# The first batch's projection chain: values, squares and three evictions on ScalarE, two elementwise steps on GpSimd

## The chip, the cores and the metric

The kernel runs on one core of a Trainium2 chip. Five engines work from their own instruction queues and meet at semaphores: TensorE (PE; PEld is its weight load), VectorE (DVE), ScalarE (ACT), GpSimd (POOL) and SyncE (SP), which issues most of the DMAs. Data lies in SBUF (128 partitions); products of TensorE land in eight PSUM banks, `pb[:, i, :]`, and other engines copy them out ("evictions"). The metric is the device time of one execution, in microseconds; lower is better.

## What is computed

Two transformer layers over x of shape (2, 1024, 128): 2 batches of 1024 tokens, 128 channels. Layer 0 is a recurrent mixing step and a routed mixture of experts; layer 1 is attention with a hash mask and a dense mixture of eight experts. Each of the four parts is added to its input and normalized. The change lies where the second part's sum is normalized and the attention of layer 1 is prepared:

```python
x = _layernorm(x + moe)                    # end of layer 0
qk = x @ qk_w.T + qk_b                     # queries and keys are the same
v = x @ v_w.T + v_b
# 16 heads of 8 channels
norms = norm(qkh); max_norm = max over the tokens of norms
xk = qkh * (0.75 / max_norm); nk2 = sum(xk * xk)
hq = concat(qkh / norms, 0, 0) @ hash_a >= 0
hk = concat(xk, 0.5 - nk2, 0.5 - nk2 * nk2) @ hash_a >= 0
scores = qkh @ qkh.T / sqrt(8) + where(hq == hk, 0, -10000)
ctx = softmax(scores) @ vh
```

The sign of a query's hash needs only q . a (a: the first eight weights); a key's hash needs the scales s and s * s of its head, which hang on the longest token of a batch.

## The kernel before

The program is two blocks with a barrier between them: `layer0_rest` and `layer1`. Within a block each engine runs the list of calls that is written under `@block.<engine>`, strictly in order, so the order of calls is the schedule. Tokens are worked in four chunks of 512 (`TPC` = 4 tiles of 128 tokens); a batch is two chunks (`CPB`). Chunks 0 and 1, the first batch, are projected at the end of `layer0_rest`, as a chain that hardly anything else runs beside; chunks 2 and 3 are projected during the attention of the first batch, in `layer1`.

The steps of the chain, by the functions of `project`:

- `collect` (L1435) adds the two returned expert rows per token to `moe`; `stats` (L1439 to L1444) takes mean and variance; `rsqrt` on GpSimd (L1410) the inverse root; `norm` (L1450) writes the normalized rows.
- `turn_x` transposes a chunk on TensorE (L1568), `take_x` copies it out on ScalarE (L1426), `qkv` multiplies it by both weights (L1577), two tiles at a time ("a pair"), into one bank: q and v of a tile side by side. From the second chunk on it waits until the pair two before has been taken.
- `take_qkv` (L1467) adds the biases on VectorE, eight instructions of 128 elements per chunk, four for q and four for v.
- `norms` squares q (L1481) and sums each head's eight squares (L1482). The products of q and the hash weights are made by `hash_terms` on GpSimd (L1415) for chunk 0 and by `hash_terms_here` on VectorE (L1476) for chunk 1; `hashes` (L1486) sums them.
- `longest_tokens` (L1493), a transpose on TensorE (L1582) and `longest_heads` (L1499 to L1502) find each head's longest token and the scales; `hash_root` on GpSimd (L1420) takes a root of a 16x1 column; `scales` (L1508) puts three columns on diagonals ("the diagonals"), TensorE spreads them to all partitions (L1586), `take_scales` (L1513 to L1518) copies them out.
- `bits_first` (L1525 to L1529) makes the bits of the queries and the terms of the keys, `bits_last` (L1534 to L1540) the bits of the keys; `counts` (L1592) and `lift` (L1546 to L1553) treat heads in which all bits agree.

`sides` lays out what the attention multiplies: `first_k`, `last_k`, `first_q`, `last_q` write the rows `ks`, `qs` and the values `va` of the first four heads; `turn_k` and `turn_q` transpose them on TensorE (L1733); `take_k` and `take_q` (L1729, L1725) evict `kT` and `qT`. Only then does the barrier open.

In `attend` the first batch's attention makes scores (L2198), exponentials on ScalarE (L2005) and products with the values (L2204). Beside it VectorE runs the second batch's projection and bits, and splits the weights of the last part (L2048, L2051).

Of the kernel before, what the change touches and what calls it, by code (L numbers as in the profile page):

```python
# [1203 lines left out]
def layer0_rest(nc, g, a, pj, pr):  # L1204

    with ExitStack() as ctx:
# [16 lines left out]
        def _(pool):  # L1223
# [19 lines left out]
        def _(dve):  # L1243
# [13 lines left out]
            pj.collect(dve, 1)  # L1257
            pj.stats(dve, 1)
            pj.norm(dve, 0)
# [21 lines left out]
            for half in range(T // CH):  # L1281
                pr.take_k(dve, 0, half, pb[:, 2 * half + 1, :])
            for half in range(T // CH):
                pr.take_q(dve, 0, half, pb[:, 2 * half, :])

        @block.tensor
        def _(pe):
# [29 lines left out]
def project(nc, g, a, ctx):  # L1317
# [65 lines left out]

    def of_chunk(buf, c):
# [77 lines left out]
    def take_qkv(dve, c, pair, ps):  # L1462
        b, t0 = c // CPB, (c % CPB) * TPC + 2 * pair
        dve.wait_ge(qkv_ready, 2 * c + pair + 1)
        for i in range(2):
# [8 lines left out]
    def hash_terms_here(dve, c):  # L1474
        weights = bcast[:, 2 * C:2 * C + DH].rearrange("p (g n d) -> p g n d", g=1, n=1)
        nc.vector.tensor_tensor(of_chunk(hashed, c), of_chunk(g.q, c), weights.broadcast_to([P, HG, TPC * HPG, DH]),  # L1476
                                ALU.mult).then_inc(hashed_ready, 1)

    def norms(dve, c):
        sq = squares(c).rearrange("p (g n d) -> p g n d", g=HG, d=DH)  # L1480
        link(dve)(nc.vector.tensor_tensor(sq, of_chunk(g.q, c), of_chunk(g.q, c), ALU.mult))  # L1481
# [1471 lines left out]
```

## Time and profile before

| | us |
|---|---|
| median of three runs | 774.47 |
| lowest, highest | 770.88, 774.96 |
| profiled execution | 773.4 |
| its span | 771.6 |
| busy: TensorE, VectorE, ScalarE, GpSimd | 669.4, 532.5, 524.9, 119.2 |

The profile is of one execution, taken by the hardware. The page gives the busy time of each engine and a strip of 40 slices of 19.3 us each; slices 12 to 14 (about 212 to 270 us) are those in which TensorE falls to 0, 6 and 5 tenths and its granted clock (PEclk, in tenths of 2.4 GHz) to 5 or 6. The timeline lists instructions of one engine in order of time: start, duration, line, output and inputs, shapes, how many were merged into the row, and in brackets how long the engine had been idle and what released it. Neighbouring VectorE instructions that need not wait for each other overlap, so the step from one start to the next is shorter than the duration. The ends of TensorE's instructions are modelled. All times in the rows are counted from the start of the span.

### The profile page before, as it was taken

How to read it: one execution, taken by the hardware profiler on the slowest of the kernel's cores; microseconds unless marked ns; L12 is line 12 of the kernel's file. 1: busy time of each engine (PE TensorE's matmuls, PEld its weight loads, DVE VectorE, ACT ScalarE, POOL GpSimd, SP SyncE). 2: the span in 40 equal slices, each digit the busy share in tenths (PEclk: the TensorE clock that was granted, in tenths of full speed). 3: DMA queues.
4: the chain of work that ended last, by engine and by line, in shares of the span. 5: the costliest groups of instructions: out<-in, count | busy, mean ns of one | idle time of the engine just before them, and what ended most of it. 6: DMA issues, size and time to landing. Idle time of an engine off the chain costs nothing.

```text
span 771.6 us, 12437 instructions
## 1 busy us (share of the span) xinstructions
PE 669.4 (87%) x4283; PEld 310.6 (40%) x4283; DVE 532.5 (69%) x1153; ACT 524.9 (68%) x813; POOL 119.2 (15%) x137
## 2 busy tenths in 40 slices
PE   5787867989904599888969999999999999999996
PEld 2455654766603333323223333333333334444442
DVE  3999777778827844566456777666676677776775
ACT  5765435778700399999958778778779876556553
POOL 2533214771641100000000000000000000000000
PEclk9999878999956599999989999999999999999999
DMA  7900000122140211111100000000000000000000
GB/s 227 287 1 1 0 9 25 50 69 67 46 128 8 82 41 43 42 42 47 37 5 1 1 1 2 1 0 1 1 1 14 2 1 1 0 15 1 0 14 15
DMA packets 34614, 25.65 MB, mean 33 GB/s; under 512 B 2245, under 2 KB 30456, under 8 KB 34552
## 3 DMA queue, kind: packets, MB, share of 16 engines
q1 hardware_dynamic: 32760, 21.10, 9.4%
q0 software_dynamic: 1792, 3.74, 1.5%
q8 instruction: 36, 0.59, 0.3%
q14 instruction: 26, 0.21, 0.1%
HBM read 16.27 MB, written 8.57 MB: 32 GB/s over the span
## 4 chain that ended last, share of the span: by engine, by line
PE 50%; issue 7%; ACT 6%; DVE 3%; POOLq 0%; POOL 0%; DVEq 0%; ACTq 0%
PE pb L2686 18%; PE pb L2204 12%; PE pb L2706 9%; PE pb L2198 6%; ACT ex_scores L2005 6%; PE pb L1733 2%; PE pb L2186 1%; PE pb L1577 1%; DVE w1l L2051 0%; PE pb L2561 0%; DVE x L2044 0%; DVE w1h L2048 0%; PE pb L1568 0%; DVE ks L1620 0%; PE pb L2695 0%
## 5 line engine op out<-in xcount | busy, mean ns | idle before, releaser
L2005 ACT ACTIVATE ex_scores<-pb 128x1024 f32<-128x1024 f32 x256 | 244.2, 1037 | 41.4 <-PE pb L2198 40.1
L2204 PE MATMUL pb<-ex_scores,va 128*32 128x512 f32 x1024 | 138.7, 615 | 0.0
L2686 PE MATMUL pb<-xh,w1h 128*128 128x512 f16 x256 | 97.1, 379 | 0.1
L2686 PE MATMUL pb<-xl,w1h 128*128 128x512 f16 x256 | 97.0, 379 | 0.0
L2686 PE MATMUL pb<-xh,w1l 128*128 128x512 f16 x256 | 97.0, 379 | 0.0
L2651 DVE TENSOR_TENSOR fd_hl<-ex_scores,fd_hh 128x512 f16<-128x512 f32 x128 | 87.2, 681 | 0.1
L2639 DVE SCALAR_TENSOR_TENSOR ex_scores<-ex_scores,pb 128x512 f32<-128x512 f32 x63 | 43.3, 688 | 59.2 <-ACT ex_scores L2608 58.9
L2198 PE MATMUL pb<-qT,kT 32*128 32x512 f32 x512 | 66.6, 509 | 16.9 <-ACT ex_scores L2005 11.5
L2614 ACT ACTIVATE fd_hh<-ex_scores 128x512 f16<-128x512 f32 x128 | 79.7, 623 | 1.1 <-DVE ex_scores L2634 1.1
L2602 ACT ACTIVATE ex_scores<-pb 128x512 f32<-128x512 f32 x65 | 38.8, 597 | 51.1 <-PE pb L2686 50.9
L2634 DVE SCALAR_TENSOR_TENSOR ex_scores<-pb,ex_scores 128x512 f32<-128x512 f32 x65 | 44.9, 691 | 34.5 <-PE pb L2686 26.9
L2608 ACT ACTIVATE ex_scores<-pb 128x512 f32<-128x512 f32 x63 | 37.7, 598 | 42.5 <-PE pb L2686 42.4
L2198 PEld LDWEIGHTS pb<-qT,kT 32*128 32x128 f32 x512 | 25.1, 186 | 78.4 <-ACT ex_scores L2005 46.0
L2706 PE MATMUL pb<-fd_hh,w1h 128*128 128x512 f16 x128 | 48.9, 382 | 0.2
L1129 ACT ACTIVATE h<-pb,cols 128x512 f32<-128x512 f32 x56 | 40.5, 723 | 12.2 <-DVE hl L1153 5.4
L2706 PE MATMUL pb<-fd_hl,w1h 128*128 128x512 f16 x128 | 48.5, 379 | 0.0
L2706 PE MATMUL pb<-fd_hh,w1l 128*128 128x512 f16 x128 | 48.5, 379 | 0.0
L2644 DVE SCALAR_TENSOR_TENSOR ex_scores<-pb,ex_scores 128x512 f32<-128x512 f32 x63 | 43.6, 692 | 6.1 <-DVE ex_scores L2639 0.4
L1153 DVE TENSOR_TENSOR hl<-h,hh 128x512 f16<-128x512 f32 x56 | 37.2, 692 | 12.6 <-ACT hh L1130 12.1
L1083 PE MATMUL pb<-w0h,hh 128*128 128x128 f16 x224 | 39.6, 223 | 3.7 <-DVE hl L1153 2.1
L1130 ACT ACTIVATE hh<-pb,cols 128x512 f16<-128x512 f32 x56 | 40.7, 727 | 0.0
L2583 POOL TENSOR_TENSOR fd_rs<-fd_vare,minus_half 128x4 f32<-128x4 f32 x4 | 4.1, 1013 | 236.4 <-DVE fd_vare L2547 236.4
(350 smaller groups left out, 1136.4 us busy)
## 6 DMA issues: line engine op xcount, KB each, us to landing
raw<-in_L_ffn_w_dram SPq DMA_DIRECT2D x16, 256.0 KB, 6.0
returned_rows<-upto SPq DMA_DIRECT2D x1, 2112.0 KB
at_raw<-in_L_ffn_Wg_dram SPq DMA_DIRECT2D x8, 256.0 KB, 2.6
at_raw<-in_L_ffn_Wu_dram SPq DMA_DIRECT2D x8, 256.0 KB, 3.2
at_raw<-in_L_ffn_Wd_dram SPq DMA_DIRECT2D x8, 256.0 KB, 3.8
sent_rows<-upto SPq DMA_DIRECT2D x1, 1584.0 KB
rows_x<-in_L_attn_x_dram SPq DMA_DIRECT2D x4, 256.0 KB, 3.0
hT<-returned_rows SPq DMA_DIRECT2D x4, 256.0 KB, 3.7
```

The lines of the kernel that those rows point to most:

```text
L1129: nc.scalar.activation(h32[:, k, :], hid_bank(k), ACT.Relu, scale=1.0 / W_SCALE, bias=b1)
L1130: nc.scalar.activation(hh[:, q % 2, k, :], hid_bank(k), ACT.Relu, scale=1.0 / W_SCALE, bias=b1).then_inc(hh_ready, 1)
L2005: nc.scalar.activation(ex_of(u)[:, 2 * pair:2 * pair + 2, :], slot(n), ACT.Exp).then_inc(exp_done, 1)
L2198: nc.tensor.matmul(slot(u * PAIRS + pair)[:, i, :], kT[part, G % 2, kt * P:(kt + 1) * P], qT[part, G % 2, half * CH:(half + 1) * CH], star ...
L2204: last = nc.tensor.matmul(ps[h * AUG:(h + 1) * AUG, :], va[:, G % 2, kt, h, :], ex_of(u)[:, h, :], start=(kt == 0), stop=(kt == GT - 1))
L2614: nc.scalar.activation(hh[:, k, :], h32[:, k % 2, :], ACT.Copy).then_inc(hh_ready, 1)
L2634: nc.vector.scalar_tensor_tensor(out=h32[:, k % 2, :], in0=ps, scalar=1.0 / W_SCALE, in1=silu[:, k % 2, :], op0=ALU.mult, op1=ALU.mult).th ...
L2639: nc.vector.scalar_tensor_tensor(out=silu[:, k % 2, :], in0=silu[:, k % 2, :], scalar=1.0, in1=gate_ps, op0=ALU.add, op1=ALU.mult).then_in ...
L2644: nc.vector.scalar_tensor_tensor(out=h32[:, k % 2, :], in0=up_ps, scalar=0.5 / W_SCALE ** 2, in1=silu[:, k % 2, :], op0=ALU.mult, op1=ALU. ...
L2651: nc.vector.tensor_tensor(hl[:, k, :], h32[:, k % 2, :], hh[:, k, :], ALU.subtract).then_inc(hl_ready, 1)
L2686: last = nc.tensor.matmul(ps, lhs[:, bass.ds(e, 1), w], rhs[:, x], start=(i == 0), stop=(i == 2))
L2706: last = nc.tensor.matmul(sum_ps(c), w[:, bass.ds(e, 1), wd], h[:, k, :], start=False, stop=False, skip_group_check=True)
```

## The change

1. VectorE normalizes chunk 0 between the second sum and the statistics of chunk 1; before, both chunks' statistics came first. TensorE turns chunk 0 and multiplies its first pair before it turns chunk 1.
2. `take_qkv` of the first batch takes q alone, both tiles of a pair in one instruction of 256 elements. The values are copied from PSUM by ScalarE (`take_values`), without their bias, which GpSimd adds later (`add_bias`). ScalarE also squares q.
3. GpSimd makes the hash products of both chunks. `hashes(1)` moves ahead of `longest_heads`.
4. The bits of the queries become a call of their own, `bits_of_queries`, ahead of the diagonals. `bits_last` uses two fused multiply-adds instead of two products and two sums; the second batch uses the same function.
5. ScalarE evicts both halves of `kT` and the second half of `qT` (`take_first`). The copy of the values into `va` moves to the end (`first_values`) and waits for GpSimd's two bias adds.
6. `qkv` of chunk 1 no longer waits for earlier pairs to be taken; waits for ScalarE's copies guard the reused banks instead.

```diff
 def _(pool):
             pj.hash_terms(pool, 0)
+            pj.hash_terms(pool, 1)
             pj.hash_root(pool, 0)
+            pj.add_bias(pool, 0, pr.cleared)
+            pj.add_bias(pool, 1, pr.cleared)
...
 def _(act):
             pj.take_x(act, 1, pb[:, 1, :])
+            pj.take_values(act, 0, (pb[:, 7, :], pb[:, 0, :]))
+            pj.take_values(act, 1, (pb[:, 2, :], pb[:, 3, :]))
+            for half in range(T // CH):
+                pr.take_first(act, True, half, pb[:, 2 * half + 1, :])
+            pr.take_first(act, False, 1, pb[:, 2, :])
...
 def _(dve):
             pj.collect(dve, 1)
+            pj.norm(dve, 0)
             pj.stats(dve, 1)
-            pj.norm(dve, 0)
             pj.norm(dve, 1)
...
             pj.longest_tokens(dve, 0)
-            pj.hash_terms_here(dve, 1)
+            pj.hashes(dve, 1)
             pj.longest_heads(dve, 0, pb[:, 7, :])
-            pj.hashes(dve, 1)
+            pj.bits_of_queries(dve, 0)
             pj.scales(dve, 0)
...
             pr.last_q(dve)
-            for half in range(T // CH):
-                pr.take_k(dve, 0, half, pb[:, 2 * half + 1, :])
-            for half in range(T // CH):
-                pr.take_q(dve, 0, half, pb[:, 2 * half, :])
+            pr.first_values(dve)
+            pr.take_q(dve, 0, 0, pb[:, 0, :])
...
 def _(pe):
             pj.turn_x(pe, 0, pb[:, 6, :])
+            pj.qkv(pe, 0, 0, pb[:, 7, :])
             pj.turn_x(pe, 1, pb[:, 1, :])
-            pj.qkv(pe, 0, 0, pb[:, 7, :])
             pj.qkv(pe, 0, 1, pb[:, 0, :])
...
+    def take_values(act, c, banks):
+        b, t0 = c // CPB, (c % CPB) * TPC
+        act.wait_ge(qkv_used, 2 * (c + 1))
+        nc.scalar.activation(squares(c).rearrange("p (g n d) -> p g n d", g=HG, d=DH), of_chunk(g.q, c), ACT.Square).then_inc(xT_ready, 1)
+        for pair in range(2):
+            last = nc.scalar.activation(
+                g.v[:, b * HG:(b + 1) * HG, t0 + 2 * pair:t0 + 2 * pair + 2, :, :].rearrange("p g t h d -> p g t (h d)"),
+                banks[pair].rearrange("p (t j g n) -> p j g t n", t=2, j=2, g=HG)[:, 1, :, :, :], ACT.Copy)
+        last.then_inc(xT_ready, 1)
+
+    def add_bias(pool, c, done):
...
+        pool.wait_ge(xT_ready, scalar_steps(c, 2))
+        nc.gpsimd.tensor_tensor(part, part, bias, ALU.add).then_inc(done, 1)
...
     def bits_last(dve, b):
         go = link(dve)
+        for part in (nsq2, tmp):
+            last = nc.vector.tensor_scalar(flat(part), flat(part), -1.0, 0.5, ALU.mult, ALU.add)
+        go(last)
         for i, part in enumerate((nsq2, tmp)):
-            go(nc.vector.tensor_scalar(flat(part), flat(part), -1.0, 0.5, ALU.mult, ALU.add))
-            go(nc.vector.tensor_scalar(flat(part), flat(part), bcast[:, 2 * C + DH + i:2 * C + DH + i + 1], None, ALU.mult))
-        go(nc.vector.tensor_tensor(flat(tmp), flat(tmp), flat(nsq2), ALU.add))
-        go(nc.vector.tensor_tensor(flat(pk), flat(pk), flat(tmp), ALU.add))
+            go(nc.vector.scalar_tensor_tensor(out=flat(pk), in0=flat(part), scalar=bcast[:, 2 * C + DH + i:2 * C + DH + i + 1],
+                                              in1=flat(pk), op0=ALU.mult, op1=ALU.add))
```

Three places in the order of instructions. On GpSimd, from the inverse roots (`pj_rs`) to the barrier (the two branches), before:

```order
L1410 TENSOR_TENSOR pj_rs<-pj_vare,minus_half 128x4 x2
L1415 TENSOR_TENSOR ctx<-q,pj_bcast 128x4x128
L1420 TENSOR_TENSOR pj_colv<-pj_colv,pj_half 16x1
L1206 UNCONDITIONAL_BRANCH
L2814 UNCONDITIONAL_BRANCH
```

and after (`ctx` holds the hash products, `pj_colv` the columns of scales, `v` the values):

```order
L1425 TENSOR_TENSOR pj_rs<-pj_vare,minus_half 128x4 x2
L1430 TENSOR_TENSOR ctx<-q,pj_bcast 128x4x128 x2
L1435 TENSOR_TENSOR pj_colv<-pj_colv,pj_half 16x1
L1458 TENSOR_TENSOR v<-v,pj_bcast 128x4x128 x2
L1206 UNCONDITIONAL_BRANCH
L2868 UNCONDITIONAL_BRANCH
```

A second hash product now stands ahead of the root, and two bias adds directly behind it.

On VectorE, from the longest tokens (`pj_mx`) to the rows of the keys (`ks`), before:

```order
L1493 TENSOR_REDUCE pj_mx<-pj_nsq 128x16
L1476 TENSOR_TENSOR ctx<-q,pj_bcast 128x4x128
L1499 TENSOR_REDUCE pj_colv<-pb 16x1
L1500 TENSOR_SCALAR pj_colv<-pj_colv 16x1
L1501 RECIPROCAL pj_colv<-pj_colv 16x1
L1502 TENSOR_SCALAR pj_colv<-pj_colv 16x1
L1486 TENSOR_REDUCE pj_qa<-ctx 128x4x16
L1508 TENSOR_SCALAR pj_diag<-ident,pj_colv 16x16 x3
L1679 COPY va<-v 128x32x8
L1680 CAST ks<-q 128x32x8
L1681 COPY ks<-ks 128x32x8
L1682 TENSOR_TENSOR ks<-q,ks 128x32x8
```

and after:

```order
L1531 TENSOR_REDUCE pj_mx<-pj_nsq 128x16
L1524 TENSOR_REDUCE pj_qa<-ctx 128x4x16
L1537 TENSOR_REDUCE pj_colv<-pb 16x1
L1538 TENSOR_SCALAR pj_colv<-pj_colv 16x1
L1539 RECIPROCAL pj_colv<-pj_colv 16x1
L1540 TENSOR_SCALAR pj_colv<-pj_colv 16x1
L1563 TENSOR_SCALAR moe<-pj_qa 128x128
L1564 TENSOR_SCALAR qbit<-moe 128x128
L1546 TENSOR_SCALAR pj_diag<-ident,pj_colv 16x16 x3
L1722 CAST ks<-q 128x32x8
L1723 COPY ks<-ks 128x32x8
L1724 TENSOR_TENSOR ks<-q,ks 128x32x8
```

The hash sum stands ahead of the small steps, the query bits stand where it stood, between the last small step and the diagonals, and the copy of the values has gone.

On TensorE, from the first turn of `rows_x` to the key's count, before:

```order
L1568 MATMUL pb<-ident,rows_x 128x128 x8
L1577 MATMUL pb<-pj_w_T,x 128x256 x8
L1582 MATMUL pb<-ident,pj_mx 16x128
L1586 MATMUL pb<-pj_diag,pj_ones 128x48
L1592 MATMUL pb<-moe,pj_ones 128x128
```

and after:

```order
L1610 MATMUL pb<-ident,rows_x 128x128 x4
L1619 MATMUL pb<-pj_w_T,x 128x256 x2
L1610 MATMUL pb<-ident,rows_x 128x128 x4
L1619 MATMUL pb<-pj_w_T,x 128x256 x6
L1624 MATMUL pb<-ident,pj_mx 16x128
L1628 MATMUL pb<-pj_diag,pj_ones 128x48
```

The first pair's products stand between the two turns; the second pair still follows the turn of chunk 1.

## Rows read from the trace of the kernel before

**Rows 1.** VectorE's timeline, first batch: start, us, engine, line, operation, tiles, count, [idle, releaser].

```profile
226.75 1.42 DVE L1435 TENSOR_TENSOR moe<-moe,hT 128x512 f32<-128x512 f32 x2 [12.92 <-DMA hT<-returned_rows]
...
233.76 1.11 DVE L1450 TENSOR_SCALAR rows_x<-moe,pj_mv,pj_rs 128x128 f32<-128x128 f32 x4 [0.20 <-POOL pj_rs L1410]
238.28 0.29 DVE L1467 TENSOR_TENSOR q<-pb,pj_bcast 128x128 f32<-128x128 f32 x1 [3.41 <-PE pb L1577]
...
239.62 0.29 DVE L1467 TENSOR_TENSOR q<-pb,pj_bcast 128x128 f32<-128x128 f32 x1 [0.45 <-PE pb L1577]
...
240.54 0.69 DVE L1481 TENSOR_TENSOR moe<-q 128x512 f32<-128x512 f32 x1
...
246.00 0.37 DVE L1493 TENSOR_REDUCE pj_mx<-pj_nsq 128x16 f32<-128x128 f32 x1
...
248.42 0.50 DVE L1508 TENSOR_SCALAR pj_diag<-ident,pj_colv 16x16 f32<-16x16 f32 x3
...
249.89 0.20 DVE L1513 COPY pj_scb<-pb 128x48 f32<-128x48 f32 x1
...
252.02 0.23 DVE L1534 TENSOR_SCALAR moe<-moe 128x128 f32<-128x128 f32 x1
...
254.36 0.20 DVE L1685 COPY ks<-kbit 128x32 f32<-128x32 f32 x1
...
259.89 0.69 DVE L1725 CAST qT<-pb 128x512 fp32r<-128x512 f32 x1 [0.16 <-PE pb L1733]
260.91 1.42 DVE L1435 TENSOR_TENSOR moe<-moe,xh 128x512 f32<-128x512 f32 x2 [0.32 <-PEq L1206]
```

**Rows 2.** VectorE's timeline, second layer: the norms of chunks 2 and 3.

```profile
265.43 1.12 DVE L1450 TENSOR_SCALAR rows_x<-moe,pj_mv,pj_rs 128x128 f32<-128x128 f32 x4 [0.25 <-POOL pj_rs L1410]
...
269.19 1.12 DVE L1450 TENSOR_SCALAR rows_x<-moe,pj_mv,pj_rs 128x128 f32<-128x128 f32 x4 [1.12 <-POOL pj_rs L1410]
```

**Rows 3.** TensorE's timeline, first batch: first turn, products, turn of the queries.

```profile
233.70 1.09 PE L1568 MATMUL pb<-ident,rows_x 128*128 128x128 f32 x4 [20.87 <-DVE rows_x L1450]
...
235.90 4.58 PE L1577 MATMUL pb<-pj_w_T,x 128*128 128x256 f32 x12
...
257.89 1.97 PE L1733 MATMUL pb<-ident,qs 128*128 128x128 f32 x8 [1.25 <-DVE qs L1699]
```

**Rows 4.** ScalarE's groups by form: count | busy us, mean ns | idle before.

```profile
L1426 ACT ACTIVATE x<-pb 128x512 f32<-128x512 f32 x4 | 2.4, 600 | 26.9 <-PE pb L1568 26.9
...
L321 ACT ACTIVATE q<-q 128x512 f32<-128x512 f32 x2 | 1.1, 614 | 0.0
```

**Rows 5.** Windows: stretch, length, busy PE, PEld, DVE, ACT, POOL, PEclk, DMA share, GB/s.

```profile
239.00:240.00 1.00, 1.00 (x5) 0.66 (x4) 0.55 (x3) 0.00 (x0) 0.00 (x0) 0.79 0.00 0
...
261.00:270.00 9.00, 6.69 (x32) 2.31 (x36) 7.35 (x30) 6.40 (x7) 2.39 (x2) 0.50 0.55 177
```

**Rows 6.** GpSimd's timeline: hash products of chunks 0 and 2, root, a scan.

```profile
240.59 1.77 POOL L1415 TENSOR_TENSOR ctx<-q,pj_bcast 128x512 f32<-128x512 f32 x1 [6.94 <-DVE v L1467]
247.77 0.54 POOL L1420 TENSOR_TENSOR pj_colv<-pj_colv,pj_half 16x1 f32<-16x1 f32 x1 [5.41 <-DVE pj_colv L1502]
...
278.45 1.39 POOL L1415 TENSOR_TENSOR ctx<-q,pj_bcast 128x512 f32<-128x512 f32 x1 [9.30 <-DVE v L1467]
...
338.44 0.29 POOL L2574 TENSOR_SCALAR_AFFINE_SELECT fd_eye<-fd_eye 128x128 f16<-128x128 f16 x1
```

**Rows 7.** VectorE's timeline beside the last two of these.

```profile
278.61 1.28 DVE L1620 COPY ks<-kbit 128x32 f32<-128x32 f32 x1
...
338.17 0.58 DVE L1508 TENSOR_SCALAR pj_diag<-ident,pj_colv 16x16 f32<-16x16 f32 x3 [0.66 <-POOL pj_colv L1420]
```

**Rows 8.** The fused multiply-add elsewhere, by line: ns min/median/max, first and last start.

```profile
L1174 DVE SCALAR_TENSOR_TENSOR moe<-pb,gate_down,moe x32: 341/344/351, 133.4 to 176.7; 128x128 f32<-128x128 f32 x32
```

**Rows 9.** Timelines of TensorE and ScalarE behind the second batch's bits.

```profile
365.67 0.66 PE L2186 MATMUL pb<-ident,x 128*128 128x128 f32 x4 [1.17 <-DVE x L2044]
...
366.82 22.68 ACT L2005 ACTIVATE ex_scores<-pb 128x1024 f32<-128x1024 f32 x24 [1.12 <-PE pb L2198]
```

More of the change, by code:

```diff
@@ L1382, in project, with scalar_steps @@
     stage.large_ready = large_ready = sem("pj_large_ready")
+    def scalar_steps(c, part):
+        if part == 0:
+            return c + 1 if c < CPB else 2 * CPB + c + 1
+        return CPB + 2 * c + part
+    stage.scalar_steps = scalar_steps
     def of_chunk(buf, c):
@@ L1426, in take_x @@
         nc.scalar.activation(xT[:, c % 2, :], ps, ACT.Copy).then_inc(xT_ready, 1)
+    def take_values(act, c, banks):
[8 more added lines that the diff above has]
+    def add_bias(pool, c, done):
+        b, t0 = c // CPB, (c % CPB) * TPC
+        part = g.v[:, b * HG:(b + 1) * HG, t0:t0 + TPC, :, :].rearrange("p g t h d -> p g t (h d)")
+        bias = bcast[:, C:2 * C].rearrange("p (g o n) -> p g o n", g=HG, o=1).broadcast_to([P, HG, TPC, C // HG])
+        pool.wait_ge(xT_ready, scalar_steps(c, 2))
+        nc.gpsimd.tensor_tensor(part, part, bias, ALU.add).then_inc(done, 1)
     def link(dve):
@@ L1464, in take_qkv @@
         dve.wait_ge(qkv_ready, 2 * c + pair + 1)
+        if c < CPB:
+            nc.vector.tensor_tensor(
+                g.q[:, b * HG:(b + 1) * HG, t0:t0 + 2, :, :].rearrange("p g t h d -> p g t (h d)"),
+                ps.rearrange("p (t j g n) -> p j g t n", t=2, j=2, g=HG)[:, 0, :, :, :],
+                bcast[:, 0:C].rearrange("p (g o n) -> p g o n", g=HG, o=1).broadcast_to([P, HG, 2, C // HG]),
+                ALU.add).then_inc(qkv_used, 1)
+            dve.wait_ge(qkv_used, 2 * c + pair + 1)
+            return
         for i in range(2):
@@ L1472, in take_qkv @@
         dve.wait_ge(qkv_used, 2 * c + pair + 1)
[L1474 to L1477, printed above, removed]
     def norms(dve, c):
         sq = squares(c).rearrange("p (g n d) -> p g n d", g=HG, d=DH)
-        link(dve)(nc.vector.tensor_tensor(sq, of_chunk(g.q, c), of_chunk(g.q, c), ALU.mult))
+        if c < CPB:
+            dve.wait_ge(xT_ready, scalar_steps(c, 1))
+        else:
+            link(dve)(nc.vector.tensor_tensor(sq, of_chunk(g.q, c), of_chunk(g.q, c), ALU.mult))
         link(dve)(nc.vector.tensor_reduce(of_chunk(nsq, c), sq, AX.X, ALU.add))
@@ L1571, in qkv @@
     def qkv(pe, c, pair, ps):
-        pe.wait_ge(xT_ready, c + 1)
-        if 2 * c + pair >= 2:
+        pe.wait_ge(xT_ready, scalar_steps(c, 0))
+        if c >= CPB:
             pe.wait_ge(qkv_used, 2 * c + pair - 1)
@@ L1729, in take_k, with take_first @@
         nc.vector.tensor_copy(kT[:, G % 2, half * CH:(half + 1) * CH], ps).then_inc(kT_ready, 1)
+    def take_first(act, k, half, ps):
+        turned, dst, ready = (k_turned, kT, kT_ready) if k else (q_turned, qT, qT_ready)
+        act.wait_ge(turned, half + 1)
+        nc.scalar.activation(dst[:, 0, half * CH:(half + 1) * CH], ps, ACT.Copy).then_inc(ready, 1)
     def turn(src, half, ps, done):
@@ L2096, in second_half @@
             if G == 2:
+                pj.bits_of_queries(dve, 1)
                 pj.bits_first(dve, 1)
```

17 lines of the change are left out of this document (12 added, 5 removed).

## The prediction

> **What bounds the kernel now.** I read the slices of the page first: between 212 and 261 us TensorE, ScalarE and GpSimd are mostly idle and only VectorE is busy. Then I read the timeline of VectorE over that stretch [rows 1]. It begins with a wait of 12.92 us for returned rows and then runs as one chain, with one large gap (3.41 us for the first products), to the last eviction, which starts at 259.89. The second layer opens behind a barrier at 260.91. Whatever ends this chain earlier moves the whole second layer, as long as nothing in that layer waits for something that has not moved; its weight loads are issued behind the same barrier. The chain is some 34 us, so only part of what leaves VectorE can count.
>
> The profiled execution took 773.4 us, its span 771.6; the sum is made against 773.4. Times below are on the trace's axis.
>
> **Norm 0 ahead of statistics 1.** The second layer's chunks 2 and 3 already run in this order: their first sum starts at 260.91 [rows 1], their norms end at 266.55 and 270.31 [rows 2], 5.64 and 9.40 later. From 226.75 this gives norm ends of 232.39 and 236.15, against 233.55 and 234.87 (start of norm 1 233.76, 1.11 long [rows 1]; norm 0 ends 0.15 ahead of the turn at 233.70 [rows 3]). So chunk 0 comes 1.16 earlier and chunk 1 comes 1.28 later.
>
> **TensorE.** The turn of chunk 0 starts at 232.54, takes 1.09 [rows 3], its copy 0.60 [rows 4]: first products at 234.32. Before, the first result was added at 238.28, 2.38 after products began at 235.90 [rows 1, 3]. But now turn 1, tied to norm 1, stands ahead of the second pair: it starts at 236.30, the second pair at 237.18, and with the same 2.38 the add comes at 239.56, against 239.62 [rows 1]. The reordering alone is worth almost nothing. Chunk 1's products no longer wait for an add and follow at once; the granted clock rose near 239.4 (0.79 over that microsecond [rows 5]), so I take 241.2 for the last result; if the clock stays at 1.2 GHz until then, 242.9.
>
> **VectorE up to the longest tokens.** Eight adds of v (0.20 apart, 1.6) and two squares (0.72 each with their gaps, from 240.54 [rows 1]) leave. Eight q adds of 128 elements become four of 256; between 0.29 for 128 and 0.69 for 512 [rows 1] I take 0.42, about what two pitches cost. A wait for ScalarE's first square is added: 0.61 [rows 4] plus two hand-overs, 0.77; VectorE has nothing else then. The second square runs beside a hash reduction. So: q of chunk 0 in at 239.98; reduction to 241.44; two q adds to 242.35; hash reduction 0.69, norm reduction 0.69 and longest tokens 0.37 to 244.15. Before it was 246.37 [rows 1]: 2.2 earlier, bounds 0.5 (late clock) and 2.4.
>
> **To the scaling diagonals.** GpSimd now makes both hash products. One took 1.77 beside a VectorE product of two SBUF operands, and 1.39 elsewhere [rows 6]; the second runs from 242.4 to about 243.8 beside reductions, so it is ready in time, and GpSimd is free again before the root is asked for. The hash reduction (0.69) now stands ahead of the four small steps (0.80) instead of filling the wait for the root (0.73: 0.54 on GpSimd [rows 6], 0.19 of hand-overs); the two query-bit instructions fill it instead, 0.52 that the later bits no longer need. With diagonals of 0.50 the stretch from the longest tokens is 2.8, against 2.55: diagonals done at 246.95 instead of 248.92 [rows 1].
>
> **The bias adds on GpSimd.** They look free, since v is wanted late: 1.39 each, by the hash product of the same size [rows 6]. But both are queued directly behind the root, whose end releases the diagonals, so they start at 246.4 just as VectorE begins the diagonals, a cast and a copy. The trace shows what this does: a copy of 32 elements that started 0.16 after a GpSimd product took 1.28, ending 0.05 after that product; the same copy at 254.36, with GpSimd idle, took 0.20 [rows 1, 6, 7]. The three diagonals took 0.50 alone [rows 1] and 0.58 when a GpSimd scan started at 338.44, between the second and third of them [rows 6, 7]. So the diagonals can be held, and a GpSimd instruction can get in between two of them. GpSimd is through at about 249.1; behind its second add VectorE still has the copy and the subtraction at least, at most two diagonals and all three of the first-key instructions. The scales are then copied between 249.65 and 250.25; I take 250.1, against 249.89 before [rows 1] and 247.85 if nothing were held. The hold gives back 2.25 of the gain.
>
> From the rows alone only one hold is certain; that would leave the copy at about 249.0. The Trainium skill, "SBUF — State Buffer", section "Who interferes with whom", says that whichever starts first of a GpSimd instruction and a VectorE instruction in a two-port mode has the shared port pair for its whole length while the other blocks. By that rule both adds hold VectorE and the kernel takes 771.7; by a single hold 770.6. The trace agrees on the blocking (1.28 against 0.20).
>
> **Bits, tail, second batch.** Two query-bit instructions are out of the path (0.52; each 0.23, as the one at 252.02 [rows 1], and a gap of 0.03). The last part (252.02 to 254.36, 2.34 [rows 1]) loses two of its steps: two scalings without a wait between them 0.41 (0.15 from start to start, then 0.26), two fused steps of 0.34 [rows 8] with gaps 0.75, two thresholds 0.53: 1.69, so 0.65 less. Then the turn of the query side, 257.89, comes 0.2 - 1.17 = 0.97 earlier. The evictions of k and the copy of v were no part of the end: TensorE was turning until 259.86 [rows 3], and the last eviction waited for that; moving them brings nothing, and the copy of v fills the same wait. ScalarE's last eviction, 0.60 against 0.69, brings 0.09. The layer starts 1.06 earlier. The same shorter bits serve the second batch: there TensorE waited 1.17 for VectorE and ScalarE, which is otherwise full with exponentials, idled 1.12 [rows 9]; the 0.65 fits into that idle time and counts in full (0 to 0.65).
>
> Sum: 773.4 - 1.06 - 0.65 = 771.7. The median of the three runs, 774.47, lies 1.07 above the profiled one, and the runs span 770.88 to 774.96; I put the forecast half way up, at 772.2.
>
> **The rivals.**
> - *One hold.* The second add comes too late to catch the copy. For: VectorE's chained instructions leave little room. Against: both adds are ready, and a scan did get between two diagonals. 770.6.
> - *No hold.* GpSimd pauses after the root long enough for VectorE, or the diagonals are not stopped. For: the diagonals are short, and the scan stretched them by 0.08 only [rows 7]. Against: the copy of 1.28, and nothing that GpSimd would wait for behind the root. Then 2.04 + 1.17 + 0.09 + 0.65 = 3.95: 769.4, faster than the bound by a hair.
> - *Slower: the clock.* At the start of attention TensorE ran at 1.2 GHz from 261 to 270, and ScalarE was busy for 6.40 of 9.00 us [rows 5]; later 24 exponentials took 22.68 without a gap [rows 9]. When the clock rises depends on how TensorE was occupied before, and the change moves this. Each microsecond at the lower level costs about 0.29, so the gain of 1.7 is gone after 6 more microseconds and beyond that the kernel is slower; another 9 give 771.7 + 2.6 = 774.3. For: the products are now broken by a gap near 233.7, and the attention starts at another moment. Against: attention itself fills TensorE, and the rise may as well come earlier.
>
> **How the numbers follow.** Two holds 0.55, one hold 0.15, no hold 0.15, slower clock 0.15. The likeliest is 772.2. The low end takes in most of no hold, 768.8; the high end the clock case with the median's offset, 775.2. A measurement can tell 0.5%, 3.87 us, from no change, that is below 770.6 or above 778.3. With runs scattered by about 2 us this takes 0.15 of the forecast, a third of one hold and over half of no hold: 0.22 faster. Slower needs some 19 us more at the low level: 0.04. The rest is 0.74.
>
> **What would show it.** Right: the adds start within 0.1 of the root's end; the diagonals or the copy behind them are stretched by over 1 us; the first scales' copy lies within 0.5 of its old distance from the first sum (23.14); the layer opens about 33.1 after the first sum instead of 34.16; the second batch's idle gap of ScalarE is near 0.5. Wrong: diagonals of 0.5 in one go and a layer that opens 31 after the first sum (no hold); a second q add far from 239.6 (my TensorE order); a GpSimd hash product that the hash reduction waits for; a later rise of the clock in attention. An eviction or square on ScalarE well over 0.6 would break the sum at its start.

## The result, and the profile after

The changed kernel took 770.77 us in the median of 20 runs (767.72 to 773.00), the kernel before 773.47 in 20 runs beside it (770.24 to 776.76). The ratio of the runs is 0.9966, with an interval of 0.995 to 0.9983: some 2.6 us less. The interval is 1.3 to 3.9 us, so the gain is clear of no change, though under 0.5%. The profiled execution took 772.6 us, its span is 770.9.

One thing has to be known before two executions are compared. The first sum of the first batch lies at 223.7 to 224.9 us in some and at 226.6 to 227.8 in others, also where nothing ahead of it differs. So times of single executions say little here, and the chain is read in distances from its first sum.

VectorE's timeline of the changed kernel, first batch (columns as in [rows 1], to which these rows answer):

```profile
226.97 1.42 DVE L1467 TENSOR_TENSOR moe<-moe,hT 128x512 f32<-128x512 f32 x2 [12.66 <-DMA hT<-returned_rows]
...
231.52 1.11 DVE L1482 TENSOR_SCALAR rows_x<-moe,pj_mv,pj_rs 128x128 f32<-128x128 f32 x4 [0.29 <-POOL pj_rs L1425]
...
235.29 1.11 DVE L1482 TENSOR_SCALAR rows_x<-moe,pj_mv,pj_rs 128x128 f32<-128x128 f32 x4 [1.13 <-POOL pj_rs L1425]
237.10 0.42 DVE L1498 TENSOR_TENSOR q<-pb,pj_bcast 128x256 f32<-128x256 f32 x1 [0.70 <-PE pb L1619]
239.28 0.42 DVE L1498 TENSOR_TENSOR q<-pb,pj_bcast 128x256 f32<-128x256 f32 x1 [1.75 <-PE pb L1619]
240.47 0.69 DVE L1520 TENSOR_REDUCE pj_nsq<-moe 128x64 f32<-128x512 f32 x1 [0.77 <-ACT moe L1446]
...
243.56 0.37 DVE L1531 TENSOR_REDUCE pj_mx<-pj_nsq 128x16 f32<-128x128 f32 x1
...
245.30 0.20 DVE L1563 TENSOR_SCALAR moe<-pj_qa 128x128 f32<-128x128 f32 x1
245.54 2.98 DVE L1564 TENSOR_SCALAR qbit<-moe 128x128 f32<-128x128 f32 x1
248.56 0.50 DVE L1546 TENSOR_SCALAR pj_diag<-ident,pj_colv 16x16 f32<-16x16 f32 x3
...
249.82 0.20 DVE L1551 COPY pj_scb<-pb 128x48 f32<-128x48 f32 x1
...
251.43 0.36 DVE L1575 TENSOR_SCALAR moe<-moe 128x128 f32<-128x128 f32 x2
251.83 0.74 DVE L1578 SCALAR_TENSOR_TENSOR moe<-moe,pj_bcast 128x128 f32<-128x128 f32 x2
...
253.13 0.20 DVE L1731 COPY ks<-kbit 128x32 f32<-128x32 f32 x1
...
259.57 1.42 DVE L1467 TENSOR_TENSOR moe<-moe,xh 128x512 f32<-128x512 f32 x2 [1.06 <-PEq L1206]
```

GpSimd's timeline of the changed kernel over the same stretch (answers to [rows 6]):

```profile
239.78 1.27 POOL L1430 TENSOR_TENSOR ctx<-q,pj_bcast 128x512 f32<-128x512 f32 x1 [4.53 <-DVE q L1498]
242.15 1.27 POOL L1430 TENSOR_TENSOR ctx<-q,pj_bcast 128x512 f32<-128x512 f32 x1 [1.10 <-DVE q L1498]
245.45 0.54 POOL L1435 TENSOR_TENSOR pj_colv<-pj_colv,pj_half 16x1 f32<-16x1 f32 x1 [2.03 <-DVE pj_colv L1540]
245.97 2.47 POOL L1458 TENSOR_TENSOR v<-v,pj_bcast 128x512 f32<-128x512 f32 x2
```

The longest tokens are done 16.96 behind the first sum, against 19.62 before. Then the second query-bit instruction, 128 elements wide, takes 2.98 us, and ends 0.09 behind the second of the two bias adds that GpSimd runs from 245.97 to 248.44. The diagonals start at 248.56, when it has ended. The copy of the scales lies 22.85 behind the first sum, where [rows 1] give 23.14, so of 2.66 us gained 0.29 are left. From that copy to the opening of the layer it is 9.75 instead of 11.02. The layer opens 32.60 behind the first sum instead of 34.16, 1.56 earlier.

ScalarE's timeline of the changed kernel behind the second batch (answers to [rows 9]), and the products that its third row waits for:

```profile
365.23 22.66 ACT L2058 ACTIVATE ex_scores<-pb 128x1024 f32<-128x1024 f32 x24 [0.46 <-PE pb L2252]
395.05 1.94 ACT L2058 ACTIVATE ex_scores<-pb 128x1024 f32<-128x1024 f32 x2 [7.15 <-PE pb L2252]
...
394.22 0.80 PE L2252 MATMUL pb<-qT,kT 32*128 32x512 f32 x4 [3.34 <-issue]
```

ScalarE's gap ahead of the 24 exponentials is 0.46 instead of 1.12, 0.66 less.

**Where the rest went in this execution.** 1.56 and 0.66 make 2.22, but the profiled time is only 0.8 less. Three things, one of them estimated, take most of the difference; none of them is a step of the change. The first sum lay 0.22 later. The clock rose from 1.2 to 2.4 GHz in attention near 269.6 (0.71 granted over 269 to 270), against 270.1 before, so it moved 0.5 where the layer's opening moved 1.34 on the axis; that is 0.8 us more of attention at 1.2 GHz, some 0.25 by the prediction's 0.29 for each. TensorE's window of that microsecond, changed kernel (columns as in [rows 5]):

```profile
269.00:270.00 1.00, 1.00 (x12) 0.19 (x4) 0.00 (x0) 1.00 (x3) 0.00 (x0) 0.71 0.00 0
```

And behind the attention the clock fell ahead of the first product (at 392.4), not behind it (at 396.4): that product takes 0.80, in the kernel before 0.51, and the wait ahead of it, put down to issue, is 3.34 instead of 3.04. The same rows of the kernel before, TensorE and ScalarE:

```profile
395.52 0.51 PE L2198 MATMUL pb<-qT,kT 32*128 32x512 f32 x4 [3.04 <-issue]
...
396.05 1.94 ACT L2005 ACTIVATE ex_scores<-pb 128x1024 f32<-128x1024 f32 x2 [6.55 <-PE pb L2198]
```

That gap of ScalarE, 7.15 against 6.55, gives back 0.6. Together this is 1.07 of the 1.42 that are missing; the other 0.35 come later and were not followed.

### The profile page after: what moved, and what is told of

Its sections match the earlier page's. It is cut to its first block, busy times and chain, and to the rows that moved or that the text cites. A ratio compares the mean times of both kernels' runs of the same rounds, so it can differ in the third digit from the quotient of the medians.

```text
span 770.9 us, 12429 instructions
## 1 busy us (share of the span) xinstructions
PE 672.4 (87%) x4283; PEld 312.9 (41%) x4283; DVE 527.7 (68%) x1131; ACT 529.3 (69%) x822; POOL 123.6 (16%) x140
## 4 chain that ended last, share of the span: by engine, by line
PE 50%; issue 7%; ACT 6%; DVE 3%; POOLq 0%; POOL 0%; DVEq 0%; ACTq 0%
PE pb L2740 18%; PE pb L2258 12%; PE pb L2760 9%; PE pb L2252 6%; ACT ex_scores L2058 6%; PE pb L1785 2%; PE pb L2240 1%; PE pb L1619 1%; DVE w1l L2104 0%; PE pb L2615 0%; DVE x L2097 0%; DVE w1h L2101 0%; PE pb L1610 0%; DVE ks L1663 0%; PE pb L2749 0%
## 5 line engine op out<-in xcount | busy, mean ns | idle before, releaser
L1153 DVE TENSOR_TENSOR hl<-h,hh 128x512 f16<-128x512 f32 x56 | 37.2, 692 | 12.5 <-ACT hh L1130 12.1
```

## The experiments

All distances from the first sum, us, from VectorE's timeline; the last column is where the granted clock rises within the chain, read in steps of 0.1 us:

| kernel | second pair's q add | longest tokens done | diagonals done | scales' copy | layer opens | clock rises |
|---|---|---|---|---|---|---|
| before | 12.87 | 19.62 | 22.17 | 23.14 | 34.16 | 12.7 |
| changed | 12.31 | 16.96 | 22.09 | 22.85 | 32.60 | 11.9 |
| changed, again (r1) | 12.48 | 17.14 | 22.26 | 23.03 | 32.77 | 12.8 |
| adds ahead (e1) | 12.48 | 17.14 | 19.81 | 20.58 | 30.33 | 12.5 |
| adds ahead, again (r2) | 12.24 | 16.90 | 19.57 | 20.35 | 30.08 | 11.8 |
| one add behind (e2) | 12.49 | 17.14 | 21.07 | 21.83 | 31.58 | 12.7 |
| bits behind (e3) | 12.17 | 16.82 | 21.63 | 22.92 | 32.67 | 11.6 |
| norm order alone (e4) | 12.47 | 19.22 | 21.77 | 22.74 | 33.76 | 13.0 |
| fused bits alone (e5) | 12.45 | 19.19 | 21.74 | 22.71 | 33.09 | 11.6 |
| adds ahead, turn behind (e6) | 11.48 | 17.08 | 19.75 | 20.52 | 30.26 | 11.6 |
| evictions alone (e7) | 12.87 | 19.61 | 22.17 | 22.94 | 33.85 | 12.9 |
| adds wait for diagonals (e8) | 12.48 | 17.13 | 19.80 | 22.67 | 32.41 | 12.9 |
| wait between the adds (e9) | 12.47 | 17.12 | 22.25 | 23.02 | 32.74 | 13.0 |

The last column explains a scatter: with the rise near 11.7 the second pair comes 0.2 to 0.4 earlier than with a rise near 12.8, and all behind it with it. So kernels are compared at like places of the rise.

**Both adds ahead of the root (e1).**

```diff
             pj.hash_terms(pool, 0)
+            pj.add_bias(pool, 0, pr.cleared)
             pj.hash_terms(pool, 1)
+            pj.add_bias(pool, 1, pr.cleared)
             pj.hash_root(pool, 0)
-            pj.add_bias(pool, 0, pr.cleared)
-            pj.add_bias(pool, 1, pr.cleared)
```

> The changed kernel with GpSimd's list in another order: hash product 0, bias add 0, hash product 1, bias add 1, and the root last. Nothing else differs, so the adds are over before VectorE comes to its query bits, diagonals, cast and copies. Theory (the two adds behind the root hold VectorE's second query-bit instruction for 2.98 us): that instruction takes 0.23 again, the diagonals follow the root by some 0.2, the first copy of the scales lies 20.4 to 20.9 us behind the first sum instead of 22.85, and the layer opens 30.2 to 30.7 behind it instead of 32.60; adds beside the small steps or the hash product may cost up to 0.5, which is the range. Rival (the 2.98 us are something else, such as the query bits waiting for their operands): the stretch stays, and the layer opens at 32.4 to 32.8. For the time: if the clock's rise in attention moves with the opening, 2.0 to 2.4 less than the changed kernel's 770.8; if it stays where it is, 0.3 of each microsecond is given back, 1.4 to 1.7 less.

VectorE's rows of e1, then GpSimd's:

```profile
242.37 0.20 DVE L1563 TENSOR_SCALAR moe<-pj_qa 128x128 f32<-128x128 f32 x1
242.61 0.23 DVE L1564 TENSOR_SCALAR qbit<-moe 128x128 f32<-128x128 f32 x1
243.17 0.50 DVE L1546 TENSOR_SCALAR pj_diag<-ident,pj_colv 16x16 f32<-16x16 f32 x3 [0.34 <-POOL pj_colv L1435]
...
236.84 1.28 POOL L1430 TENSOR_TENSOR ctx<-q,pj_bcast 128x512 f32<-128x512 f32 x1 [4.70 <-DVE q L1498]
238.07 1.27 POOL L1458 TENSOR_TENSOR v<-v,pj_bcast 128x512 f32<-128x512 f32 x1
239.29 1.27 POOL L1430 TENSOR_TENSOR ctx<-q,pj_bcast 128x512 f32<-128x512 f32 x1
240.52 1.27 POOL L1458 TENSOR_TENSOR v<-v,pj_bcast 128x512 f32<-128x512 f32 x1
242.52 0.55 POOL L1435 TENSOR_TENSOR pj_colv<-pj_colv,pj_half 16x1 f32<-16x1 f32 x1 [0.73 <-DVE pj_colv L1540]
```

The theory holds: the query bits take 0.23 again, and the layer opens 2.44 earlier than in r1, whose clock rises at nearly the same place. The adds cost nothing where they stand now: VectorE's reductions beside them take 0.69 and its two q adds, which read the products from PSUM, 0.88 together, as in the changed kernel. The time was 768.98 (766.43 to 769.65, 7 runs), ratio to the kernel before 0.9947 (0.9928 to 0.9966); that is 1.8 below the changed kernel's 770.77, between the two cases that were expected for the clock.

**One add behind the root (e2).** Of the same list only add 1 stays behind the root.

```diff
             pj.hash_terms(pool, 0)
+            pj.add_bias(pool, 0, pr.cleared)
             pj.hash_terms(pool, 1)
             pj.hash_root(pool, 0)
-            pj.add_bias(pool, 0, pr.cleared)
             pj.add_bias(pool, 1, pr.cleared)
```

> The changed kernel with bias add 0 directly behind hash product 0, so that only add 1 is queued behind the root. Theory (VectorE is held until the last add behind the root ends): the second query-bit instruction takes 1.6 to 1.9 us instead of 2.98, one add of 1.24 less; the first copy of the scales lies about 21.6 behind the first sum, and the layer opens about 31.3 behind it. Rival (a single hold of a fixed length, whatever stands behind the root): about 2.98 again and 32.6. Rival (VectorE gets its turn at the end of the root, and only an add that has started holds it): 0.5 and 30.7 or less, with the add's hold on the diagonals.

VectorE's and GpSimd's rows of e2:

```profile
242.45 1.78 DVE L1564 TENSOR_SCALAR qbit<-moe 128x128 f32<-128x128 f32 x1
...
242.36 0.55 POOL L1435 TENSOR_TENSOR pj_colv<-pj_colv,pj_half 16x1 f32<-16x1 f32 x1 [1.95 <-DVE pj_colv L1540]
242.89 1.25 POOL L1458 TENSOR_TENSOR v<-v,pj_bcast 128x512 f32<-128x512 f32 x1
```

The query bits take 0.23, 1.78 and 2.98 us with no, one and two adds behind the root, and the opening moves with them (30.33, 31.58, and 32.77 in r1): the hold goes with the number of ready adds.

**The query bits behind the first-key instructions (e3).**

```diff
-            pj.bits_of_queries(dve, 0)
             pj.scales(dve, 0)
             pr.first_k(dve)
+            pj.bits_of_queries(dve, 0)
```

> The changed kernel with the two query-bit instructions moved behind the diagonals and the three first-key instructions, so that VectorE asks for nothing between the four small steps and the root, and first meets the adds with a diagonal, which waits for the root. Theory (whatever VectorE instruction of this kind comes first is held until the last of the two queued adds ends, with no turn in between): the first diagonal takes 2.2 to 2.6 us, the other two are undisturbed, the first copy of the scales lies 23.0 to 23.6 behind the first sum (the query bits, 0.5, now stand on the path) and the layer opens 32.8 to 33.4 behind it. Rival (the prediction's alternation: VectorE gets in when one add ends, and the next add goes ahead of the next diagonal): two diagonals, or a diagonal and the cast behind, are stretched by about 1.2 each, none over 1.6; the opening is the same within 0.3, so the durations decide.

The first diagonal in e3's timeline, now the first of VectorE to meet the adds:

```profile
245.63 2.44 DVE L1546 TENSOR_SCALAR pj_diag<-ident,pj_colv 16x16 f32<-16x16 f32 x1 [0.65 <-POOL pj_colv L1435]
```

It takes 2.44 instead of 0.22, the two behind it 0.22 each: held through both adds, no alternation. The opening (32.67) came 0.1 to 0.7 earlier than expected: since a diagonal is itself the held instruction, the diagonals are done 0.46 earlier than in the changed kernel (0.14 of it by earlier longest tokens), and the query bits on the path take no more than that back.

**Norm order alone, on the kernel before (e4).**

```diff
             pj.collect(dve, 1)
+            pj.norm(dve, 0)
             pj.stats(dve, 1)
-            pj.norm(dve, 0)
...
+            pj.qkv(pe, 0, 0, pb[:, 7, :])
             pj.turn_x(pe, 1, pb[:, 1, :])
-            pj.qkv(pe, 0, 0, pb[:, 7, :])
```

> The kernel before with one part of the change alone: norm 0 ahead of statistics 1 on VectorE, and chunk 0's first pair of products ahead of the turn of chunk 1 on TensorE. Theory (the second pair then stands behind the turn of chunk 1, so the reordering alone is worth nothing): norms end 5.7 and 9.4 us behind the first sum, the first results are added about 1.3 earlier than before, the longest tokens and the opening of the layer lie within 0.4 of the kernel before: 19.25 and 34.16 behind the first sum. Rival (chunk 0's earlier start is worth something by itself): opening 0.8 to 1.3 earlier, 32.9 to 33.4.

The first pair's add comes 10.13 behind the first sum, 1.40 earlier than in [rows 1], the second pair's 12.47, 0.40 earlier, and that 0.40 runs through to the opening (33.76). The clock rose no earlier than before, so the 0.40 is the reordering's own, at the edge of what was expected: a little, not nothing.

**The fused bits alone (e5)**, on the kernel before.

```diff
-        for i, part in enumerate((nsq2, tmp)):
-            go(nc.vector.tensor_scalar(flat(part), flat(part), -1.0, 0.5, ALU.mult, ALU.add))
-            go(nc.vector.tensor_scalar(flat(part), flat(part), bcast[:, 2 * C + DH + i:2 * C + DH + i + 1], None, ALU.mult))
-        go(nc.vector.tensor_tensor(flat(tmp), flat(tmp), flat(nsq2), ALU.add))
-        go(nc.vector.tensor_tensor(flat(pk), flat(pk), flat(tmp), ALU.add))
+        for part in (nsq2, tmp):
+            last = nc.vector.tensor_scalar(flat(part), flat(part), -1.0, 0.5, ALU.mult, ALU.add)
+        go(last)
+        for i, part in enumerate((nsq2, tmp)):
+            go(nc.vector.scalar_tensor_tensor(out=flat(pk), in0=flat(part), scalar=bcast[:, 2 * C + DH + i:2 * C + DH + i + 1],
+                                              in1=flat(pk), op0=ALU.mult, op1=ALU.add))
```

> The kernel before with one part of the change alone: the last part of the key bits in two scalings and two fused steps instead of six steps, for both batches. Theory: that part, from the first scaling to the copy of the key bits, takes 1.69 instead of 2.34; the layer opens 33.5 behind the first sum instead of 34.16, and in the second batch ScalarE's idle gap ahead of the 24 exponentials shrinks from 1.12 to about 0.5. Rival (other waits take the place): the opening moves by less than 0.4, or the gap of ScalarE stays above 0.8.

VectorE's rows of e5, and ScalarE's behind the second batch:

```profile
252.45 0.36 DVE L1534 TENSOR_SCALAR moe<-moe 128x128 f32<-128x128 f32 x2
252.85 0.74 DVE L1537 SCALAR_TENSOR_TENSOR moe<-moe,pj_bcast 128x128 f32<-128x128 f32 x2
...
254.15 0.20 DVE L1686 COPY ks<-kbit 128x32 f32<-128x32 f32 x1
...
366.00 22.68 ACT L2006 ACTIVATE ex_scores<-pb 128x1024 f32<-128x1024 f32 x24 [0.47 <-PE pb L2199]
```

From the first scaling to the copy of the key bits it is 1.70, and the gap of ScalarE is 0.47: both as expected. The opening moved by 1.07; 0.43 of it stands at the scales' copy already, ahead of the fused steps, and comes with the early rise of the clock (11.6).

**The evictions alone (e7)**, on the kernel before: three evictions on ScalarE, the copy of the values behind the last query side.

```diff
+            for half in range(T // CH):
+                pr.take_first(act, True, half, pb[:, 2 * half + 1, :])
+            pr.take_first(act, False, 1, pb[:, 2, :])
...
-            for half in range(T // CH):
-                pr.take_k(dve, 0, half, pb[:, 2 * half + 1, :])
-            for half in range(T // CH):
-                pr.take_q(dve, 0, half, pb[:, 2 * half, :])
+            pr.first_values(dve)
+            pr.take_q(dve, 0, 0, pb[:, 0, :])
...
```

> The kernel before with one part of the change alone: three of the four first evictions of the turned sides on ScalarE, and the copy of the values moved from ahead of the first-key instructions to behind the last query side. Theory (the last eviction waits for TensorE, which turns the query sides without a break, and the copy fills a wait): the layer opens 0 to 0.1 earlier, plus at most 0.2 where the copy of the values stood ahead of the scales' copy, so 33.9 to 34.2 behind the first sum. Rival (VectorE's two evictions of the keys stood on the path): 33.4 or less.

The layer opens 0.31 earlier, 0.05 beyond the expected bound: 0.20 at the scales' copy, where the copy of the values had stood in the way, and 0.11 at the last eviction.

**The second pair ahead of the turn (e6)**, on e1.

```diff
-            pj.turn_x(pe, 1, pb[:, 1, :])
             pj.qkv(pe, 0, 1, pb[:, 0, :])
+            pj.turn_x(pe, 1, pb[:, 1, :])
```

> As the run with both adds ahead, and on TensorE chunk 0's second pair of products stands ahead of the turn of chunk 1, no longer behind it. Theory (the second pair comes late only because the turn, tied to norm 1, stands ahead of it): the second q add comes about 1.34 behind the first, as in the kernel before, so at 11.5 us behind the first sum and not at 12.3; chunk 1's turn and products come some 0.7 later, and the layer opens 0 to 0.6 earlier than with the adds ahead alone. Rival (chunk 1's products become the bound): the second q add is as early, but VectorE then waits for chunk 1, and the layer opens as late or up to 0.5 later.

VectorE's rows of e6, then ScalarE's:

```profile
238.24 0.42 DVE L1498 TENSOR_TENSOR q<-pb,pj_bcast 128x256 f32<-128x256 f32 x1 [0.91 <-PE pb L1619]
240.01 0.69 DVE L1520 TENSOR_REDUCE pj_nsq<-moe 128x64 f32<-128x512 f32 x1 [1.35 <-ACT moe L1446]
...
238.80 0.60 ACT L1441 ACTIVATE x<-pb 128x512 f32<-128x512 f32 x1 [4.50 <-PE pb L1610]
239.29 0.62 ACT L1446 ACTIVATE moe<-q 128x512 f32<-128x512 f32 x1
```

The second add is 1.0 earlier, and nothing comes of it: chunk 1's copy now stands ahead of chunk 0's square on ScalarE, VectorE waits 1.35 for the square, and chunk 1's products are later. The layer opens at 30.26, 0.07 ahead of e1, but 0.18 behind r2, whose clock rises at nearly the same place (11.8, here 11.6): that is the rival. The time was 769.08 (767.55 to 772.10, 10 runs), ratio 0.9962 (0.9944 to 0.998).

**Adds that wait for the diagonals (e8), and a wait between the adds (e9).** Both ask how a held VectorE gets its turn; e8 makes the adds wait for the diagonals.

```diff
         pool.wait_ge(xT_ready, scalar_steps(c, 2))
+        pool.wait_ge(diag_ready, 1)
         nc.gpsimd.tensor_tensor(part, part, bias, ALU.add).then_inc(done, 1)
```

> The changed kernel with one wait more: each bias add on GpSimd also waits for VectorE's three diagonals, so nothing is ready behind the root when the root ends. Theory (a ready add behind the root holds the next VectorE instruction of the exposed kind, and two ready adds hold it through both): the second query-bit instruction takes 0.23 and the diagonals 0.50 again, 0.2 behind the root; then one instruction of the first-key group (the cast or the copy of 256 elements) takes 2.3 to 2.7 us, and the first copy of the scales is as late as in the changed kernel, 22.5 to 23.0 behind the first sum, opening 32.3 to 32.8. Rival (the root itself is what holds the query bits, 16x1 elements or not): the query bits take 0.4 or more, with no add ready. Rival (VectorE gets in between the adds): two instructions are stretched by about 1.2 each.

VectorE's rows of e8, then GpSimd's:

```profile
242.77 0.23 DVE L1565 TENSOR_SCALAR qbit<-moe 128x128 f32<-128x128 f32 x1
243.33 0.50 DVE L1547 TENSOR_SCALAR pj_diag<-ident,pj_colv 16x16 f32<-16x16 f32 x3 [0.33 <-POOL pj_colv L1435]
243.75 0.27 DVE L1723 CAST ks<-q 128x256 fp32r<-128x256 f32 x1
244.06 1.33 DVE L1724 COPY ks<-ks 128x256 f32<-128x256 f32 x1
245.30 1.48 DVE L1725 TENSOR_TENSOR ks<-q,ks 128x256 f32<-128x256 f32 x1
...
242.68 0.54 POOL L1435 TENSOR_TENSOR pj_colv<-pj_colv,pj_half 16x1 f32<-16x1 f32 x1 [2.04 <-DVE pj_colv L1541]
243.97 2.53 POOL L1459 TENSOR_TENSOR v<-v,pj_bcast 128x512 f32<-128x512 f32 x2 [0.75 <-DVE pj_diag L1547]
```

With no add ready behind it the root holds nothing. The hold moves to the copy and the subtraction, one add each: here VectorE did get in between, as the second rival said, and the price was nearly the same (scales' copy 22.67, in r1 23.03).

The other edit, e9, puts a wait ahead of the second add:

```diff
+        if c == 1:
+            pool.wait_ge(s2_ready, 1)
         pool.wait_ge(xT_ready, scalar_steps(c, 2))
```

> The changed kernel with one more wait on GpSimd between the two bias adds, on a semaphore that the root has already waited for, so it costs only its own instruction. It asks why VectorE got in between the two adds where each had a second wait ahead of it (copy 1.33, subtraction 1.48), and not where they stood back to back (2.98, 2.44). Theory (a wait instruction between two GpSimd instructions is enough to let VectorE in): the second query-bit instruction takes 1.6 to 1.9 instead of 2.98, and a diagonal behind it 1.2 to 1.5; the first copy of the scales stays within 0.3 of 22.4 to 23.0 behind the first sum. Rival (the wait makes no difference; what asks, or when, decides): 2.9 to 3.1 for the query bits, undisturbed diagonals of 0.50.

VectorE's rows of e9:

```profile
243.65 2.98 DVE L1566 TENSOR_SCALAR qbit<-moe 128x128 f32<-128x128 f32 x1
246.67 0.50 DVE L1548 TENSOR_SCALAR pj_diag<-ident,pj_colv 16x16 f32<-16x16 f32 x3
```

The query bits took 2.98 again, the diagonals 0.50: the rival. GpSimd's wait is recorded ahead of the root already, as those of e8 are ahead of the first add, so a wait in the list is not one between the adds in time. Why VectorE got in between in e8 alone stays open.

**The changed kernel and the adds-ahead kernel side by side (r1, r2).**

> The changed kernel itself, as the yardstick for the next one on the same chip: 770.8 in the median, 767.7 to 773.0, the first copy of the scales 22.4 to 22.9 behind the first sum and the layer's opening 32.2 to 32.7, by where the clock rises in the chain (its rise lay between 11.6 and 13.0 behind the first sum so far).

> The kernel with both bias adds ahead of the root, once more, beside the changed kernel on the same chip. Theory: the layer opens 2.3 earlier than in the changed kernel, 29.9 to 30.4 behind the first sum, and the time is 1.2 to 2.4 less; less than 2.3 because the clock's rise in attention and its fall behind it don't move in step with the opening. Rival (all of it is given back to the clock): within 0.8 of the changed kernel.

The changed kernel took 770.29 (769.69 to 772.66, 7 runs), ratio 0.9974 (0.9958 to 0.9989); its scales' copy (23.03) and opening (32.77) lie 0.13 and 0.07 behind what was expected. With the adds ahead it was 769.80 (766.58 to 771.10, 7 runs), ratio 0.9958 (0.9941 to 0.9976). The medians differ by 0.5 here, which is the rival's range, and by 1.8 in the earlier runs (768.98 against 770.77), so the version with the adds ahead is likely the better one, but its time is not told apart from the changed kernel's by these runs. Their two profiled executions, whose first sums lie 0.12 apart, show what becomes of the hold: the opening is 2.57 earlier (256.79 against 259.36), the clock rises in attention 0.97 earlier (265.8 against 266.7), the 24 exponentials start 2.14 earlier (361.96 against 364.10), and the time is 768.92 against 770.81, 1.89 less, as the theory had it. One pair of executions doesn't settle the medians.

## Why the prediction came out as it did

The median, 770.77, is 1.4 below the forecast and in its range. The forecast of 772.2 with a gain of 1.71 stands on 773.9 for the kernel before, which took 773.47 in the 20 runs: that is 0.4. The other 1.0 is the gain, 2.70 instead of 1.71, though 1.71 lies in the interval of 1.3 to 3.9. The two terms of the sum measured 1.56 (1.39 in r1) and 0.66, together 2.05 to 2.22; the rest of the 2.70 was not followed. Of the terms some were right and some were not. (In the strip of the page before, TensorE's slices 12 to 14 are 0, 4 and 5 tenths, not 0, 6 and 5; nothing in the sum rests on it.)

- *Norms.* Forecast 5.64 and 9.40 behind the first sum, measured 5.66 and 9.43.
- *"The reordering alone is worth almost nothing."* This step failed in size: 0.40 (e4). The second pair did start behind turn 1, 10.46 behind the first sum (forecast 10.43), but its add followed 1.85 (changed) and 2.02 (r1) later, not 2.38. The 2.38 is the first pair's. In the kernel before the second pair's products began at 237.60, and its add at 239.62 [rows 1] came 2.02 later; with this the forecast add lies 12.45 behind the first sum, as measured in r1 (12.48). TensorE's rows of the kernel before, the turn of chunk 1 and the second pair's first product:

```profile
235.02 1.08 PE L1568 MATMUL pb<-ident,rows_x 128*128 128x128 f32 x4 [0.23 <-DVE rows_x L1450]
...
237.60 0.63 PE L1577 MATMUL pb<-pj_w_T,x 128*128 128x256 f32 x1
```

  The first pair's products, from 235.90 [rows 3], followed a turn without a pause too, so a pause is not the reason; why its add comes later behind its products is not shown.
- *Longest tokens.* Forecast 17.40 (244.15 on the axis of before), measured 16.96 and 17.14, earlier mostly by that same term. The wait for the square is 0.77, as forecast.
- *The collision.* Its place and its price held, and that the adds behind the root hold VectorE: they start at the root's end, and VectorE loses what was gained. The forecast gave back 2.25; at like places of the clock's rise the scales' copy lies 2.45 (e1, r1) and 2.50 (r2, changed) later than without the hold. Both adds count, so the rivals of one hold and of no hold fell. Three parts failed. The diagonals were named as held, but it was the query-bit instruction ahead of them, which the change puts there as filling; the diagonals took 0.50 in one go, which is half of the prediction's sign for no hold. And "a GpSimd instruction can get in between two of them" is not how both adds came to count: one instruction of VectorE waited for both (2.98, and 2.44 in e3). Only e8 shows the alternation. And behind the second add all three diagonals were left, not two at most: from its end to the scales' copy it was 1.38, where 1.15 was the most that the forecast gave.
- *The adds' end.* Forecast 22.35 behind the first sum, measured 21.47 (changed), 0.88 earlier: 0.44 by the longest tokens, 0.21 by a shorter stretch from them to the adds, 0.23 by the adds, 1.25 each instead of 1.39 (2.47 together, 2.7 in the forecast). Of this the longer rest behind the adds (1.38, where 1.0 was taken) gives back 0.38, so that the scales' copy lies at 22.85 and not at 23.35. That the forecast came so near is in part luck: these misses cancel.
- *Bits, tail, second batch.* Query bits and fused steps together with the last eviction were to bring 1.26 from the scales' copy on; measured 1.27 (9.75 instead of 11.02). In the second batch 0.65 was forecast and 0.66 measured.
- *"Moving them brings nothing, and the copy of v fills the same wait."* This step failed: with the copy of the values ahead of the scales' copy, VectorE and not TensorE came last there, and moving it brings 0.20 (e7); 0.11 more comes at the last eviction, where 0.09 was forecast.
- *The layer's opening.* 1.06 forecast, 1.56 and 1.39 measured (changed, r1). The difference, 0.50 and 0.33, lies almost whole ahead of the scales' copy, in the terms above.
- *The clock as a rival.* In the profiled execution it took part of the gain, as 0.8 us more at 1.2 GHz at the start of attention and as the 0.6 in the gap behind it, but not all. In r1 the rise came 7.4 behind the opening, against 9.2 in the kernel before, so nothing was lost there. What places the rise was not tried.

The Trainium skill, "SBUF — State Buffer", section "Who interferes with whom", says for the hold that whoever issues first has the shared pair for its whole instruction. The trace agrees on the blocking. By the recorded starts, though, the query bits began at 245.54, ahead of the add at 245.97, and still waited; so here the recorded starts don't tell who comes first. Another record does fit the rule: GpSimd's drain at the end of the block, listed behind both adds, is recorded from 245.4, ahead of the query bits, so by then both adds may have been issued. It does not settle e8, where the drain is recorded at 244.0, close to the start of the copy (244.06), and the copy went ahead of the second add. That it is a port that is held is the Trainium skill's statement; the runs show the waiting alone.

## What to carry to other kernels

Work that is put on GpSimd because nobody waits for it was free here only where VectorE was doing something that it doesn't hold; a long ready instruction queued behind a short one that VectorE waits for holds the very next steps of that chain. Put such work ahead of the short one, beside reductions or reads of PSUM, and look in the trace for one VectorE instruction that takes ten times its usual length. And a term read from the first of several like steps (2.38 here) need not fit the second (2.02): read it from the step that takes the same place.

## What was not expected of the hardware

- Two GpSimd adds of 1.25 us back to back held one VectorE instruction through both, in the changed kernel, r1 and e9 (2.98 each) and in e3 (2.44); the query-bit instruction of 0.23 was not held by the root itself, which ran beside it (0.54; e1, r2, e6, e8).
- The held instruction's recorded start lay 0.43 ahead of the add's (245.54 and 245.97; in e2 242.45 and 242.89, 0.44). Undisturbed it would have been over by 245.77, before the add began by the record. Either the hold begins ahead of the recorded start, or the record of the add starts late; the runs don't tell which.
- The clock's rise in attention followed the layer's opening by 7.4 (r1) to 10.0 us (changed), so an opening that is some tenths earlier may bring more or less than itself.
